# Two transformer blocks on one core: transfers respaced, query rows double-buffered, one score bank moved to ScalarE and GpSimd

## The diff under test

- `q_rows`: two buffers `qx` with a semaphore each; three DMAs of 24 rows, which read the same 8 rows three times (a broadcast dimension), in place of nine of 8 rows; the rows of group m+2 are issued when those of m are used.
- SP's side transfers stand further apart and later; the one-hot buffer is single; `VALUES` moves by 5 to 8 steps; attention starts at step 16 and its 66 stages are spread over 47 steps.
- `ye` has four buffers, so ACT waits for the add of expert e-4, not e-2.
- The first key round leaves the prologue; rounds and strikes of sequence 0 fill steps 0 to 3, the later DVE work moves too.
- Prologue: router products of both sequences come before the key products; the shared pieces run in the order 0, 1, 4, 2, 3, and only the second waits for the query signs; ACT makes the signs earlier; POOL clears `sk` before the first gather and does one `shared_hidden` after it.
- Score loop: the fourth bank of each unit is copied by ACT into the ring and masked there by POOL; DVE masks three. The variance step and its square root come half a unit later.

```diff
@@ buffers
-        qx = v3(carve(4 * S // 2, ROWS).bitcast(BF16), 4, S)
+        qx_at = used[0]
+        carve(4 * S // 2)
...
-        onehot = [carve(ONEHOT, at=at).bitcast(BF16) for at in (ex_at, early)]
+        onehot = carve(ONEHOT, at=early).bitcast(BF16)
...
+        qx = [v3(carve(4 * S // 2, ROWS, at=at).bitcast(BF16), 4, S) for at in (qx_at, nat_at)]
...
-        ye = v3(carve(2 * D), 2, D)
+        carve(2 * D)
+        ye = [carve(D, at=at) for at in (used[0] - 2 * D, used[0] - D, nat_at + NT * D, nat_at + NT * D + D)]
@@ stages
-        FIRST_STAGE = 15
+        FIRST_STAGE = 16
...
-            bounds = [max(0, x - FIRST_STAGE) * 11 // 8 for x in (e, e + 1)]
+            bounds = [max(0, x - FIRST_STAGE) * (4 * NG + 2) // (E - 1 - FIRST_STAGE) for x in (e, e + 1)]
...
-        VALUES = {10 + i: i for i in range(4)} | {17 + i: 4 + i for i in range(4)}
-        VALUES |= {28 + i: 8 + i for i in range(4)} | {35 + i: 12 + i for i in range(4)}
+        VALUES = {15 + i: i for i in range(4)} | {24 + i: 4 + i for i in range(4)}
+        VALUES |= {34 + i: 8 + i for i in range(4)} | {43 + i: 12 + i for i in range(4)}
@@ sync, q_rows
-                if m:
-                    sp.wait_ge(s_lp, 4 * m)
-                else:
+                if m > 1:
+                    sp.wait_ge(s_lp, 4 * (m - 1))
+                if m == 0:
                     sp.wait_ge(s_qst, 16 * 2 * PARTS * Q4)
                 for a in range(PARTS):
-                    for ap in range(PARTS):
-                        first = (a * PARTS + ap) * 2 * Q4
-                        sp.dma_start(qx[first:first + 2 * Q4, :, :].rearrange("r c n -> r (c n)"), q_v[a, :, m, :])\
-                          .then_inc(s_qxl, 16)
+                    first = a * PARTS * 2 * Q4
+                    sp.dma_start(qx[m % 2][first:first + PARTS * 2 * Q4, :, :].rearrange("r c n -> r (c n)"),
+                                 q_v[a, :, m, :].unsqueeze(0).broadcast_to([PARTS, 2 * Q4, 4 * S]))\
+                      .then_inc(s_qxl[m % 2], 16)
@@ sync, expert loop
-                if e in (5, 23):
-                    positions_out(e // 20)
-                if e in (6, 14, 24, 32):
-                    positions_everywhere((6, 14, 24, 32).index(e))
-                if e in (7, 25):
+                if e in (7, 24):
                     keys_out(e // 20)
                 if e in (8, 26):
+                    positions_out(e // 20)
+                if e in (10, 27):
                     keys_in(e // 20)
-                if e in (9, 27):
+                if e in (11, 20, 30, 39):
+                    positions_everywhere((11, 20, 30, 39).index(e))
+                if e in (12, 29):
                     keys_again(e // 20)
-                if e == 10:
+                if e == 9:
                     q_rows(0)
+                if e == 13:
+                    q_rows(1)
                 for n in stages(e):
                     m, s = divmod(n, 4)
-                    if s == 1 and m + 1 < NG:
-                        q_rows(m + 1)
+                    if s == 1 and m + 2 < NG:
+                        q_rows(m + 2)
@@ gpsimd
-            for i in range(2):
-                shared_hidden(i)
+            pool.wait_ge(s_qpart, 2)
+            pool.wait_ge(s_qmp, 2)
+            nc.gpsimd.memset(sk_all, 0.0).then_inc(s_fill, 1)
+            shared_hidden(0)
...
+            def fourth_masked(u):
+                f = u % 2
+                a = aring[:, (4 * u + 3) % 8, :]
+                pool.wait_ge(s_a1c, u + 1)
+                pool.wait_ge(s_wall, 1)
+                nc.gpsimd.tensor_tensor(a, a, wmask[:, HH * f + 12:HH * f + 16, :].rearrange("p h n -> p (h n)"),
+                                        ALU.mult).then_inc(s_a1g, 1)
...
                     centred(t - 2)
+                fourth_masked(2 * t)
+                fourth_masked(2 * t + 1)
                 if t >= 3:
                     gated(t - 3)
@@ scalar
-                act.wait_ge(s_sc[u % 2], free)
-                nc.scalar.activation(ye[:, u % 2, :], PS[3][:, 0:D], ACT.Copy, scale=gate_now[:, u:u + 1])\
+                if e >= 4:
+                    act.wait_ge(s_sc[u % 2], 16 * (e // 2))
+                nc.scalar.activation(ye[u], PS[3][:, 0:D], ACT.Copy, scale=gate_now[:, u:u + 1])\
...
+            def fourth_scores(u):
+                act.wait_ge(s_a1p, 4 * u + 4)
+                if u >= 2:
+                    act.wait_ge(s_yTp, u - 1)
+                nc.scalar.activation(aring[:, (4 * u + 3) % 8, :], PS[3][:, :], ACT.Copy).then_inc(s_a1c, 1)
@@ vector
-            top_round(0, 0)
             router_shift()
-            take_away(0, 0)
...
-                if e == 0:
-                    top_round(0, 1)
...
+                if e < 4:
+                    if e:
+                        take_away(0, e - 1)
+                    top_round(0, e)
...
                 for q in range(4):
+                    if q == 3:
+                        normalisation(u, q)
+                        continue
                     a = 4 * u + q
                     dve.wait_ge(s_a1p, a + 1)
@@ tensor
-            pe.wait_ge(s_qm, 2)
-            for i in range(5):
+            for i in (0, 1, 4, 2, 3):
                 shared_up(i)
...
-                    if a >= 4 and q % 2 == 0:
-                        pe.wait_ge(s_a1, a - 2)
+                    if u and q == 0:
+                        pe.wait_ge(s_a1, 3 * u - 1)
+                    if u and q == 2:
+                        pe.wait_ge(s_a1, 3 * u)
+                        pe.wait_ge(s_a1c, u)
...
-                pe.wait_ge(s_a1, 4 * u + 4)
+                pe.wait_ge(s_a1, 3 * u + 3)
+                pe.wait_ge(s_a1g, u + 1)
```

More of the change, by code:

```diff
@@ L314, in block_kernel @@
         s_qst = sem("q_stored")
-        s_qxl = sem("qx_loaded")
+        s_qxl = [sem(f"qx_loaded{i}") for i in range(2)]
         s_xe = [sem(f"xe_gathered{i}") for i in range(4)]
@@ L718, in keys_copies @@
                 nc.scalar.activation(keys[:, b, 1, :], PS[2 + b][:, :], ACT.Copy, scale=-1.0).then_inc(s_keys, 1)
-            xnT_copies(0, range(TPB))
-            keys_copies(0)
-            xnT_copies(0, range(TPB, NT))
+            xnT_copies(0)
             act.wait_ge(s_lgs, 1)
             nc.scalar.activation(sc[:, :, 0:E], lg, ACT.Exp).then_inc(s_lge, 1)
-            keys_copies(1)
+            for b in range(B):
+                keys_copies(b)
             for t in range(NT):
@@ L741, in _ @@
             nc.scalar.activation(qparts[:, :, 0, :], q32, ACT.Copy).then_inc(s_qp0, 1)
+            for k in range(2):
+                act.wait_ge(s_qmp, k + 1)
+                nc.scalar.activation(qmask[:, 4 * k:4 * k + 4, :], PS[k][:, :].rearrange("p (t h) -> p t h", t=4),
+                                     ACT.Sign).then_inc(s_qm, 1)
             act.wait_ge(s_gate, 1)
@@ L769, in shared_tanh @@
                   .then_inc(s_sht, 1)
-            for i in range(3):
-                shared_out(i)
+            shared_out(0)
             act.wait_ge(s_wff, 32)
@@ L907, in _ @@
                     u = 2 * t + f
+                    if u + 1 < UNITS:
+                        fourth_scores(u + 1)
+                    if t >= 2 and f == 0:
+                        group_std(t - 2)
                     act.wait_ge(s_yTp, u + 1)
@@ L1348, in _ @@
             for h in range(H1):
[L1349 to L1350 removed]
+                ins = nc.vector.scalar_tensor_tensor(wmask[:, h, :], ident, urow[:, h:h + 1], wmask[:, h, :],
+                                                     ALU.mult, ALU.add)
+                if h < H1 - 1:
+                    note(ins)
+            ins.then_inc(s_wall, 1)
             settle()
+            dve.wait_ge(s_wall, 1)
             for t in range(NT):
@@ L1408, in _, with normalisation @@
             norm_stages = (group_means, group_variances, group_scale)
+            def normalisation(u, q):
+                for stage, norm in enumerate(norm_stages):
+                    t, odd = divmod(u - 3 - stage, 2)
+                    if t >= 0 and not odd:
+                        norm(t, q)
             for u in range(UNITS):
@@ L1425, in _ @@
                                             ALU.mult).then_inc(s_a1, 1)
-                    for stage, norm in enumerate(norm_stages):
-                        t, odd = divmod(u - 3 - stage, 2)
-                        if t >= 0 and not odd:
-                            norm(t, q)
+                    normalisation(u, q)
                 if u >= 1 and (u - 1) % 8 < 6:
@@ L1472, in _ @@
             pe.wait_ge(s_wqkg, 32)
-            pe.wait_ge(s_xnT, TPB)
-            qk_product(1, 0, s_kp)
-            xn_transposes(0, range(TPB, NT))
-            pe.wait_ge(s_xnT, NT)
-            for t in range(NT):
-                last = product(PS[6][:, t * E:(t + 1) * E], [(xnT[:, c, tok(t)], wg[:, c, :]) for c in range(DC)])
+            for b in range(B):
+                if b == 1:
+                    xn_transposes(0, range(TPB, NT))
```

(12 more changed lines are left out.)

83 lines of the change are left out of this document (37 added, 46 removed).

## What the kernel has to compute

```python
# attention with 128 heads whose q and k are scalars: only the 32 largest and 32 smallest keys count
attn_top = softmax(q[..., None] * top_keys[:, :, None, :])       # used where q > 0
attn_bot = softmax(q[..., None] * bot_keys[:, :, None, :])       # used where q <= 0
out = q_pos * (attn_top @ top_vals) + (1 - q_pos) * (attn_bot @ bot_vals);  x1 = out @ Wo.T
# mixture of 64 experts, top 6 of a router's softmax, 128 slots per expert; and one shared gated MLP
ye = (silu(xe @ w1.T) * (xe @ w3.T)) @ w2.T;   routed[token] += gate * ye
z = (silu(xf @ sw1.T) * (xf @ sw3.T)) @ sw2.T
x = x + x1 + routed + z
```

```python
r, k, v, g = (projections of x mixed with the token before it)
att = (r @ k) * w_mat            # w_mat[i, j] = w**(i-j-1) below the diagonal, u on it, 0 above
y = att @ v + (r @ state) * wb;  state = ws * state + (k * wk) @ v
out = (groupnorm(y) * gamma + beta) * silu(g) @ Wo.T
x = x + out + relu(xn @ w_fc.T)**2 @ w_proj.T
```

## Where the time went without the edit

| What | Value |
| --- | --- |
| Time, median of 3 runs | 601.24 us (599.37 to 604.68) |
| Profiled execution, its own time | 598.79 us |
| Its span (first to last instruction) | 597.1 us |
| PE busy | 479.6 us, 80% |
| DVE busy | 356.5 us, 60% |
| POOL busy | 251.1 us, 42% |
| ACT busy | 204.6 us, 34% |
| DMA moved | 78.68 MB, mean 132 GB/s |
| Mean granted PE clock | 0.90 |

### One profiled run, no edit

How to read it: one execution, slowest core, us unless ns; L and a number is a source line. 1 busy time by engine, 2 the same in 40 slices (tenths; PEclk the granted TensorE clock), 3 DMA queues, 4 the chain that set the end, 5 groups by cost and what they waited for, 6 DMA issues and landing times.

```text
span 597.1 us, 8113 instructions
## 1 busy us (share of the span) xinstructions
PE 479.6 (80%) x2672; PEld 299.3 (50%) x2672; DVE 356.5 (60%) x973; ACT 204.6 (34%) x595; POOL 251.1 (42%) x233
## 2 busy tenths in 40 slices
PE   3979767788776967969778777679789989998967
PEld 1654345455444544646444444447533678454536
DVE  4599175735676435546666554251677648696983
ACT  1275322323333334434443433241075504021112
POOL 3059696755545433636555434341022001033443
PEclk9698997987989879989898777898899999797997
DMA  8920557968967667978787666633500000000002
GB/s 307 314 89 21 129 144 170 273 158 233 271 155 189 197 157 184 241 204 207 199 211 181 158 146 167 156 65 99 167 1 0 1 1 1 1 1 2 1 2 71
DMA packets 45417, 78.68 MB, mean 132 GB/s; under 512 B 10432, under 2 KB 26144, under 8 KB 44640
## 3 DMA queue, kind: packets, MB, share of 16 engines
q1 hardware_dynamic: 32480, 56.92, 30.6%
q0 software_dynamic: 12896, 21.24, 18.6%
HBM read 62.38 MB, written 14.97 MB: 130 GB/s over the span
## 4 chain that ended last, share of the span: by engine, by line
PE 43%; DMA 16%; DVE 11%; SPq 11%; issue 7%; POOL 6%; ACT 6%; DVEq 0%; ACTq 0%; POOLq 0%
PE ps L1445 30%; DMA big<-q_dram 10%; SPq L511 5%; DVE big L1423 4%; PE ps L1579 3%; PE ps L1732 2%; PE ps L1450 2%; DMA k_dram<-big 2%; DMA big<-routed 1%; PE ps L1559 1%; SPq L444 1%; SPq L445 1%; PE ps L1748 1%; PE ps L1586 1%; PE ps L1524 1%
## 5 line engine op out<-in xcount | busy, mean ns | idle before, releaser
L1445 PE MATMUL ps<-big 128*128 128x352 f32 (+4 forms) x768 | 241.7, 460 | 22.4 <-DMA big<-in_w 4.8
L1445 PEld LDWEIGHTS ps<-big 128*128 128x128 f32 (+2 forms) x768 | 151.6, 209 | 86.9 <-issue 48.6
L626 POOL DMA_INDIRECT routed<-big x64 | 103.4, 1616 | 144.2 <-ACT big L798 137.7
L619 POOL DMA_INDIRECT big<-tok_tab,big x64 | 64.6, 1010 | 23.3 <-issue 17.4
L1111 DVE SCALAR_TENSOR_TENSOR big<-big,ps 128x176 f32<-128x176 f32 x64 | 21.5, 336 | 81.3 <-ACT big L792 76.8
L1119 DVE COPY big<-ps 88x256 f32<-88x256 f32 x64 | 26.9, 420 | 59.4 <-PE ps L1559 56.3
L1445 PE MATMUL ps<-xnT,big 128*128 128x512 f32 (+1 forms) x104 | 53.3, 670 | 8.1 <-ACT big L748 4.4
L1579 PE MATMUL ps<-big 72*128 72x512 bf16 x64 | 22.4, 437 | 36.1 <-DMA big<-q_dram 36.1
L792 ACT ACTIVATE big<-ps 128x176 f32<-128x176 f32 x64 | 20.3, 316 | 75.8 <-PE ps L1445 68.7
L805 ACT ACTIVATE big<-ps 128x512 f32<-128x512 f32 x64 | 34.7, 598 | 33.3 <-PE ps L1579 33.3
L786 ACT ACTIVATE nat_tmp<-big 128x1 f32<-128x1 f32 x64 | 13.0, 203 | 93.3 <-PE ps L1450 89.1
(11 more groups left out here) (198 smaller groups left out, 666.3 us busy)
## 6 DMA issues: line engine op xcount, KB each, us to landing
big<-in_w SPq DMA_DIRECT2D x64, 352.0 KB
big<-in_w SPq DMA_DIRECT2D x64, 176.0 KB
big<-q_dram SPq DMA_DIRECT2D x144, 32.0 KB
big<-lo_tab SPq DMA_DIRECT2D x4, 1024.0 KB
routed<-big POOLq DMA_DIRECT2D x2, 1152.0 KB
big<-routed SPq DMA_DIRECT2D x4, 512.0 KB, 8.4
q_dram<-big SPq DMA_DIRECT2D x24, 64.0 KB
tok_tab<-xn SPq DMA_DIRECT2D x1, 1280.0 KB, 5.0
```

The costliest lines, as they stand in the source:

```text
L619: nc.gpsimd.indirect_dma_start(xe[:, e % SLOTS, :], None, tok_tab, bass.IndirectOffsetOnAxis(ap=sidx[:, e:e + 1], axis=0))\
L626: nc.gpsimd.indirect_dma_start(routed[e % 2], bass.IndirectOffsetOnAxis(ap=sidx[:, e:e + 1], axis=0), ye[:, e % 2, :], None, compute_op=AL ...
L1445: last = nc.tensor.matmul(o, w, m, start=(n == 0), stop=(n == len(pairs) - 1))
```

## A guess before measuring

PE's waits for query rows and weights were taken to bound the expert loop, nearly full VectorE and PE the score loop. Terms -4.5, -0.5, -8, -29, -5 sum to -47; 598.8 - 47 + 2.4 = 554 us, range 524 to 596.

## On the chip

Run time went down by 5.8%.

The changed kernel takes 567.35 us (median of 4 runs, 564.33 to 567.80) against 601.24 us before: a ratio of 0.942, 95% interval 0.937 to 0.947. That is 33.9 us faster. The forecast was 554, so the sign and the range held and the size was 13 us too good. Runs more than 1.5% above the quickest of the same kernel are called slow and left out of comparisons.

A forecast was written before the change was run, and what follows sets the result against it.

The forecast's parts named there:

- the key round brings nothing by itself: Prologue: taking the key round from VectorE gains nothing alone, as PE's products before the slot search are only reordered.
- the 36.1 us of waits go: Experts 15 to 62: rows issued a group earlier remove PE's query-row waits, taking 255.0 us to 218.9.
- I give back 4 us: Experts 15 to 62: allowance of 4 us for weight waits at a DMA share of 0.83.
- my 226: Experts 15 to 62: forecast length in us, 4.7 per expert, a gain of 29 from 255.0.
- the rival with three engines: Expert loop: query rows with outer count 3 load three DMA engines, which set the loop; 589 us, chance 0.18.
- the sign I had named for it: Expert loop: a mean DMA share that falls while the loop stays long would show three engines setting it.
- spacing: Experts 5 to 14: side transfers some three steps apart keep SP from standing before weight loads; stage gain 8 us.
- My 0.9 us for a second set of rows: Experts 5 to 14: DMA time added by another 0.295 MB of query rows, reckoned on 16 engines.
- the variance steps move within idle room: nothing: Score loop: moving the variance steps was claimed to cost or gain no time.
- GpSimd ... was idle for 5.45, which hides them: Score loop: GpSimd's two new products of 1.27 us per pair of units fit its 5.45 us idle time.
- the fourth bank brings nothing: Score loop rival: PE is the real bound or GpSimd comes late, so no gain; 559 us, chance 0.08.
- the 5 us themselves: Score loop: gain forecast from two fewer VectorE masks per pair, half of 10.2 us; bounds +5 to -10.

The follow-up runs named there:

- the old prologue's run: Changed kernel with query rows at outer count 24 and early square root, plus first key round, key products and key copies back before the experts: 540.49 us, ratio 0.899.

## Review

### Why the prediction was right, and where it was off

*Prologue and experts 0 to 4*: forecast -5.0 together, measured -4.8. The chain was as told: PE waits for VectorE's slots at 58.66, the transposes come back 0.77 us late instead of 5.09, and the first gather starts at 62.12 instead of 67.39. In the timeline of the changed kernel:

```profile
58.66 0.33 PE L1570 MATMUL ps<-cst,big 128*128 128x128 f32 x1 [1.61 <-DVE big L1118]
...
59.37 0.22 DVE L1122 TENSOR_SCALAR nat_tmp<-ps 128x64 f32<-128x64 f32 x1 [0.77 <-PE ps L1572]
...
62.12 1.11 POOL L629 DMA_INDIRECT big<-tok_tab,big  x1 [0.60 <-DVE big L1128]
```

Of these 5.3 us 3.7 reach the first tanh; where the rest goes isn't shown. That the key round brings nothing by itself is borne out by the old prologue's run.

*Experts 15 to 62*: forecast -29, measured -26.7. The step "the 36.1 us of waits go" held to the full. The step "I give back 4 us" to the DMA load was mis-sized: 19.0 us of weight waits came. With 19 in place of 4 the sum would have been 241 us, so that 228.3 lies near my 226 is luck: TensorE was busy 8.2 us less than I reckoned (194.9 against 200.0 and 3.1 for the values, at a clock of 0.93 instead of 0.90), and its other waits were 4.5 us shorter. The reason was wrong as well. I tied the waits to a DMA share of 0.83, but with an outer count of 24 the share is 0.89 and the waits are fewer. The 12.2 us that are left then are still three times my 4, and no run takes them apart. The other 6.8, and the lower clock, come with the outer count of 3, as the rival with three engines has it, though the sign I had named for it, a mean share that falls, did not show: it rose from 0.72 to 0.84. The rival's price was too high: I had those engines set the whole loop (589 us in all), with 244 us of work in this stage. The stage with them took 228.3, so 244 was too high, and the time per MB, which holds the small packets too, was the part of it most in doubt. The count of 3 cost 16 us in all (567.35 to 551.33).

*Experts 5 to 14*: forecast -8, measured -4.4. The step itself, spacing, is right, since its removal, with the work that moves along, costs 7.0 us there in the profile; SP's wait of 5.9 us is gone. But the first groups of query rows fall into this stage too, and with an outer count of 3 they take back some 5 us: with 8 or 24 the stage is 35.8 to 39.2 in seven kernels, about the 38.8 forecast, with 3 and the new places it is 42.4 to 45.7 in four. My 0.9 us for a second set of rows "on 16 engines" was that error, and longer issues of the key read are a part of what it left out.

*Score loop*: forecast -5, measured +2.8, and the largest miss. The step that failed is "the variance steps move within idle room: nothing". The steps I looked at are VectorE's; what mattered was their partner on ScalarE. With the copy of the fourth bank the square root was put behind it and behind the yn copy, and VectorE, in order, holds a mask behind the reciprocal. Moved alone to its earlier place, it takes the loop from 74.1 to 68.2 us. I had weighed ScalarE by its busy time, 11.9 of 69.3 us, which says nothing of what stands in front of what. "GpSimd ... was idle for 5.45, which hides them" failed as well, in a way I hadn't priced: its products hide, but VectorE's operations beside them don't. The rival "the fourth bank brings nothing" (559 less its own 554, so +5 us) is what holds in the time with the order mended; as built the bank is worse than that. So the 5 us themselves were too much: with the order mended the loop is 68.2 us against 70.4 in the profiles, 2.2 less.

*The end*: +1.4 us, not forecast. From the last output it is 19.8 us against 19.3; the rest is the last unit's products, which the table counts here. Kernels with the same end spread from 18.8 to 20.4 us after their last output, so I leave it open.

### What to carry to other kernels

When a transfer repeats its source, put the repeated dimension inside, and look at the outer count that is left: here a count of 3 cost 16 us that the mean DMA share couldn't show. Work that is moved to an engine with idle time delays what stands behind it in that engine's queue: list for each instruction there who waits for it, above all small ones such as a square root between two engines. A wait that goes is to be priced together with the wait that comes next: the change took away 36.1 us of one and brought 19.0 of another. And compare loops pair by pair at one clock, since their lengths hold the clock too.

### What the runs showed that was not expected

VectorE's small operations with two inputs in SBUF end when GpSimd's do. In the timeline of the changed kernel L1434 starts at 515.82 and takes 0.72 us instead of 0.18, up to within 0.05 us of the end of GpSimd's L704:

```profile
515.73 0.76 POOL L704 TENSOR_TENSOR xn<-xn,big 128x256 f32<-128x256 f32 x1
...
515.82 0.72 DVE L1434 TENSOR_TENSOR gst<-gst 128x32 f32<-128x32 f32 x1
```

The reciprocal (353 ns there and 353 without the products) and the masks out of PSUM (673 and 675) are not stretched. The Trainium skill, "SBUF — State Buffer", section "Who interferes with whom", says so: a VectorE instruction with two SBUF inputs contends with a GpSimd instruction that reads SBUF, over a read port that the two engines share, and the order of issue decides which of them waits. These rows agree with it. L1431, with one SBUF input, is stretched as well (558 ns in this loop, 182 in the old one with an outer count of 24); that the sentence on two inputs doesn't cover, and it stays open.

The clock is the other surprise. With the rows' outer count at 24, the long stretch runs at 0.98 instead of 0.93, and 8.2 of the 14.3 us won there are TensorE working faster on the same products. In the score loop the opposite is seen: pairs of one kernel run at 1.00 and, right after, at 0.68.
